# Gate scores of a routed layer: padded weights as the stationary side, in four column strips

## The edit

The gate's weights are padded from 8 to 32 columns and become the stationary side: each of the four feature blocks is loaded into a column strip of its own, and the block of `hT`, 256 tokens wide, moves past it. The four strips write four partial scores, 32 partitions each, to PSUM. ScalarE copies them to `strips`, and a second product (`gate_sum`) has that copy as the stationary side and a stack of four unit matrices, a new part of `const`, as the moving side: it sums the partial scores and turns them back to tokens on partitions. The sum of group g-1 is issued before the score of group g, and the copy of group g-1 before the copies of group g.

```diff
@@ -64,7 +64,8 @@
 CPERM = CFIRST + P
 CWIN = CPERM + P
 CBAD = CWIN + WQ
-CN = CBAD + 3
+CSUM = CBAD + 3
+CN = CSUM + 2 * H
 
 
 def shape_constants():
@@ -95,6 +96,7 @@
     side = np.where(wraps, -1.0, 1.0)
     c[:, CBAD], c[:, CBAD + 1], c[:, CBAD + 2] = 2 * centre, side, side * (reach ** 2 - centre ** 2)
     c[:, CONE] = 1.0
+    c[:, CSUM:CSUM + 2 * H] = (p % (2 * H))[:, None] == np.arange(2 * H)[None, :]
     c[:, CORD:CORD + E] = np.arange(E, 0, -1)[None, :]
     c[:, CTRI:CTRI + P] = p[:, None] < p[None, :]
     c[:, CIOTA:CIOTA + P] = p[None, :]
@@ -1362,7 +1364,9 @@
         s_done, a_done, n_done, w_done = m.count("s", 2), m.count("a", 2), m.count("n", 2), m.count("w", 3)
         row_done = m.count("row")
         x2_done, kept = m.count("x2"), m.count("kept")
-        Wg, wg_in = m.sb("Wg", [P, KC, E]), m.count("wg_in")
+        Wg, wg_in = m.sb("Wg", [P, KC, 2 * H]), m.count("wg_in")
+        strips = [m.sb(f"strip{j}", [P, GT]) for j in range(2)]
+        st_ps, st_cp = m.count("st_ps"), m.count("st_cp")
         by_rows = "p c n -> p (c n)"
         rows_in = [f[0]["q"], f[0]["k"], f[0]["v"], xs, h, x1[0], cT]
         rows_in = [b[:].rearrange("p a n -> p (a n)").rearrange("p (t d) -> p t d", t=TT) for b in rows_in]
@@ -1857,17 +1861,25 @@
                         last = nc.tensor.transpose(front.ps[:, tile % 3, c * P:(c + 1) * P], rows_h[g][:, j, c * P:(c + 1) * P], k["ident"])
                     last.then_inc(gt_ps.sem, 1)
 
+            def gate_sum(g):
+
+                pe.wait_ge(st_cp.sem, st_cp.at(g, 1))
+                for j in range(TT):
+                    at_ = (g * TT + j) * E
+                    mm = nc.tensor.matmul(front.ps[:, 3, at_:at_ + E], strips[g % 2][:, j * P:(j + 1) * P], const[:, CSUM:CSUM + E],
+                                          start=True, stop=True)
+                mm.then_inc(gs_ps.sem, 1)
+
             def gate_score(g):
 
                 if g == 0:
                     pe.wait_ge(wg_in.sem, wg_in.at(0, 16))
+                else:
+                    gate_sum(g - 1)
                 pe.wait_ge(gt_cp.sem, gt_cp.at(g * TT + TT, 0))
-                for j in range(TT):
-                    at_ = (g * TT + j) * E
-                    for c in range(KC):
-                        mm = nc.tensor.matmul(front.ps[:, 3, at_:at_ + E], hT[:, c, j * P:(j + 1) * P], Wg[:, c, :],
-                                              start=(c == 0), stop=(c == KC - 1))
-                mm.then_inc(gs_ps.sem, 1)
+                for c in range(KC):
+                    mm = nc.tensor.matmul(front.ps[c * 2 * H:(c + 1) * 2 * H, 3, P:P + GT], Wg[:, c, :], hT[:, c, :], start=True, stop=True)
+                mm.then_inc(st_ps.sem, 1)
 
             def group(t, last, has_prev=True):
                 n, i = t.next(), t.r
@@ -1970,6 +1982,7 @@
             gate_turn(7)
             gate_score(6)
             gate_score(7)
+            gate_sum(7)
 
         @block.scalar
         def _(act):
@@ -2023,9 +2036,15 @@
                 act.wait_ge(gvar.sem, gvar.at(b, 1))
                 nc.scalar.activation(grs[:, 0:n], gmv[:, 0:n, 1], ACT.Sqrt, bias=EPS).then_inc(gstd.sem, 1)
 
+            def gate_strips(g):
+                act.wait_ge(st_ps.sem, st_ps.at(g, 1))
+                if g >= 2:
+                    act.wait_ge(gs_ps.sem, gs_ps.at(g - 2, 1))
+                nc.scalar.activation(strips[g % 2][:], front.ps[:, 3, P:P + GT], ACT.Copy).then_inc(st_cp.sem, 1)
+
             def gate_copy(g):
                 if g:
-                    act.wait_ge(gs_ps.sem, gs_ps.at(g, 0))
+                    gate_strips(g - 1)
                 for j in range(TT):
                     tile = g * TT + j
                     act.wait_ge(gt_ps.sem, gt_ps.at(tile, 1))
@@ -2107,6 +2126,7 @@
             gate_deviation(3)
             gate_copy(6)
             gate_copy(NG - 1)
+            gate_strips(NG - 1)
 
 
 def running_sum(nc, chain, bufs, n):
@@ -2363,7 +2383,7 @@
 
     out["aWout_rows"] = np.repeat(v["L0_attn_W_out_init"][0].reshape(DI, KC, HQ, 1, HD).transpose(2, 3, 0, 1, 4), BG,
                                   axis=1).reshape(P, KC, HD)
-    out["gate"] = feature_blocks(v["L0_ffn_gate_w"].T)
+    out["gate"] = np.pad(feature_blocks(v["L0_ffn_gate_w"].T), ((0, 0), (0, 0), (0, 2 * H - E)))
     out["expert"] = v["L0_ffn_expert_w"].transpose(0, 2, 1).reshape(E, KC, P, D).transpose(0, 2, 1, 3)
     return {n: np.ascontiguousarray(w) for n, w in out.items()}
```

## What the kernel has to compute

```python
B, L, D, E = 64, 32, 512, 8
x = x + xattn(ctx, layernorm(x))
x = x + attn(layernorm(x))
h = layernorm(x)
scores = jnp.einsum('bsh,eh->bse', h, gate_w)            # gate_w: (8, 512)
chosen = jnp.argmax(scores, axis=-1)
onehot = jax.nn.one_hot(chosen, gate_w.shape[0], dtype=x.dtype)
expert_out = jnp.einsum('bsh,efh->bsef', h, expert_w)
x = x + h + jnp.einsum('bsef,bse->bsf', expert_out, onehot)
```

## Where the time went without the edit

| | before |
|---|---|
| median of 3 runs (lowest to highest) | 1106.15 us (1105.52 to 1107.12) |
| profiled execution | 1105.41 us, span 1103.6 us |
| TensorE busy | 991.9 us (90%) |
| VectorE busy | 715.0 us (65%) |
| ScalarE busy | 436.9 us (40%) |
| mean granted TensorE clock | 0.937 |
| gate scores on TensorE (L1868) | 128 products, first at 916.8 us, last at 974.0 us |
| VectorE idle before it copies the scores (L1722) | 9.6 us, released by L1868 |
| `gate_copy` (L2032) waiting for a score | 5.0 us, 2 times |

### One profiled run, no edit

How to read it: one execution, slowest core, us unless ns; L and a number is a source line. 1 busy time by engine, 2 the same in 40 slices (tenths; PEclk the granted TensorE clock), 3 DMA queues, 4 the chain that set the end, 5 groups by cost and what they waited for, 6 DMA issues and landing times. The chain is left out here.

```text
span 1103.6 us, 24083 instructions
## 1 busy us (share of the span) xinstructions
PE 991.9 (90%) x9852; PEld 697.8 (63%) x9852; DVE 715.0 (65%) x1643; ACT 436.9 (40%) x946; POOL 253.2 (23%) x305
## 2 busy tenths in 40 slices
PE   4999899999999849899999999999999868947997
PEld 4887455555565437586867768586767747744443
DVE  3575477677676846488787878788787858341332
ACT  1221255666756653342534434252434425201110
POOL 0457465565563400000000000000000000013553
PEclk9999999999999969899999999999999878756999
DMA  4374111101101010100101010010100212264441
GB/s 151 115 296 183 48 64 47 52 35 66 67 20 41 39 59 1 39 2 1 59 1 59 1 59 2 14 47 1 59 1 21 87 68 78 77 274 157 156 156 40
DMA packets 27824, 75.68 MB, mean 69 GB/s; under 512 B 4606, under 2 KB 9150, under 8 KB 25664
## 3 DMA queue, kind: packets, MB, share of 16 engines
q1 hardware_dynamic: 20256, 53.12, 13.4%
q0 software_dynamic: 5152, 12.59, 3.5%
q10 hardware_dynamic: 2304, 8.39, 1.9%
HBM read 56.79 MB, written 22.81 MB: 72 GB/s over the span
## 5 line engine op out<-in xcount | busy, mean ns | idle before, releaser
L1096 ACT ACTIVATE aw_cT<-aw_psum_av 32x256 f32<-32x256 f32 x128 | 80.3, 627 | 35.2 <-PE aw_psum_av L1017 34.1
L2293 PE MATMUL ex_psum_y<-ex_We,ex_gT 128*128 x184 | 85.1, 608 | 0.0
L617 POOL TENSOR_TENSOR aw_wtent<-aw_tent,aw_e 128x800 f32<-128x800 f32 x32 | 49.4, 1544 | 115.0 <-DVE aw_e L613 113.5
L1445 POOL COPY fw_x<-fw_x 128x1024 f32<-128x1024 f32 x4 | 4.2, 1039 | 297.3 <-DMA xh_scr<-fw_x 297.3
L1775 PE MATMUL fw_psum_front<-all_even,all_aWq 128*128 128x256 f32 x256 | 63.5, 398 | 7.0 <-PEq L245 7.0
L1775 PE MATMUL fw_psum_front<-all_even,all_aWk 128*128 128x256 f32 x256 | 61.2, 383 | 0.1
L1775 PE MATMUL fw_psum_front<-all_even,all_aWv 128*128 128x256 f32 x256 | 60.6, 385 | 0.0
L986 PE MATMUL ld_psum_kv<-all_xWv,er_c 128*128 128x512 f32 x128 | 59.9, 612 | 0.0
L488 PE MATMUL pj_psum_q<-pj_hT,pj_Wq 128*128 128x256 f32 x256 | 59.1, 391 | 0.0
L1775 PEld LDWEIGHTS fw_psum_front<-all_even,all_aWq 128*128 128x128 f32 x256 | 49.5, 198 | 14.7 <-issue 7.5
L1775 PE MATMUL fw_psum_back<-all_aWo,fw_oT 128*128 128x512 f32 x128 | 57.0, 599 | 0.0
(11 more groups left out here) (292 smaller groups left out, 2136.9 us busy)
## 6 DMA issues: line engine op xcount, KB each, us to landing
ex_We<-expert SPq DMA_DIRECT2D x1, 8192.0 KB, 22.8
er_craw<-ctx SPq DMA_DIRECT2D x8, 704.0 KB, 4.5
pj_x<-x_tok SPq DMA_DIRECT2D x8, 512.0 KB, 3.7
q_scr<-pj_QT ACTq DMA_DIRECT2D x8, 512.0 KB, 3.1
er_Qr<-q_scr SPq DMA_DIRECT2D x8, 512.0 KB, 3.4
c_scr<-aw_cT ACTq DMA_DIRECT2D x8, 512.0 KB, 3.3
all_wide<-c_scr SPq DMA_DIRECT2D x8, 512.0 KB, 5.1
all_wide<-x_lb SPq DMA_DIRECT2D x8, 512.0 KB, 5.7
```

The costliest lines, as they stand in the source:

```text
L617: return eng.tensor_tensor(self.wtent[:], self.tent[r][:], bc(self.e[:].rearrange("p u k -> p (u k)"), 2, self.wr), ALU.mult)
L1096: mm = nc.scalar.activation(cT[t.p][rows].rearrange("p c (q b) -> p b c q", b=BG)[:, 2 * j:2 * j + 2], ps_av[rows, :, :, hq * L:(hq + 1) * ...
L1445: nc.gpsimd.tensor_copy(x2[:], x1[t.p][:]).then_inc(kept.sem, 1)
L2293: mm = nc.tensor.matmul(ps_y[:, r % 2, :], gT[r % 2][:, c, :], We[:, bass.ds(which, 1), c, :].rearrange("p o d -> p (o d)"), start=(c == 0 ...
```

## A guess before measuring

The prediction took one chain through TensorE, with the gate scores in it, to bound the end of the recurrent stage. Its terms 1.7 + 1.6 + 0.4 + 0.4 = 4.1 us less gave 1102.0 us, range 1099.5 to 1105.0.

## Measured

Run time stayed within half a per cent, down by 0.34%.

The changed kernel takes 1100.87 us, the median of 11 runs (1099.42 to 1105.54), against 1105.52 us before in the same comparison (11 runs, 1103.88 to 1107.12). The ratio is 0.9966, with a 95% interval of 0.9952 to 0.998: 4.65 us less by the medians, 3.8 us by the ratio. The runs scatter over 6.1 us where those of before scatter over 3.2 us. They also fall into groups by the mean granted clock: six runs at 0.943 to 0.944 take 1099.42 to 1100.87 us, four at 0.934 to 0.937 take 1104.03 to 1105.54 us, and one at 0.940 takes 1102.28 us.

The account below looks back on a forecast made before the run.

Parts of the forecast that it names:

- The place: End of the recurrent stage from about 940 us: one chain through TensorE holding the gate scores; 4.1 us less in all.
- groups 6 and 7: Last two gate scores on the TensorE chain: 1.7 us less for group 6, 1.6 us less for group 7.
- groups 0 to 2: Early gate scores in the recurrence: they stand before waits for VectorE, so nothing is saved.
- The overlap of the strips: New gate score on TensorE: four products of 256 columns in four column strips overlap, 0.75 us at half clock.
- The sizes at half clock: New gate work on TensorE: 0.75 us for a score's four products, about 0.45 us for their sum (0.6 for group 7).
- each old score is 16 products: Old gate score on TensorE: 16 products of 8 columns, each with a fresh weight load, 3.42 to 3.58 us at half clock.
- the copy and its handovers: Added ScalarE copy of the strips, 256 columns: 0.45 us plus 0.1 us per handover, 0.65 us for group 7.
- The earlier normalisation: Last normalisation: group 4 frees TensorE and ScalarE earlier, so it can start sooner, 0.4 us less.
- Group 3: Its score saves 2.3 us on TensorE, but the next product waits for VectorE's masks: about 0.4 us less.
- the clock's rise: TensorE clock at the end of the recurrent stage: its rise from half to full stays where it is.
- The strongest way to the other side: Output projection: less TensorE work delays the clock's rise, half clock costs 7 us more, about 1109 us; slower 0.07 overall.

## Afterwards

### Why the prediction came out right, and which steps missed

The prediction was 4.1 us less, 1102.0 us. Measured were 1100.87 us in one set (ratio to before 0.9966) and 1103.6 us in another (0.9972); the mean of all 21 runs is 1102.42 us. The main cause of the gain is the shorter work of the late groups' scores on the chain at the end. The chain from the last output projection to the copy of the scores took 15.64 us before (6.06 and 9.58 us) and, at like clocks in the second trace of the change, 13.04 us after (5.33 and 7.71 us). With the new form in groups 4 to 7 alone the kernel has the ratio 0.9972, the same as the full change beside it, and this chain takes 12.37 us. With it in groups 0 to 3 alone the ratio is 0.999 (0.9968 to 1.0012), and the chain takes 16.40 us, none of it saved.

**The place.** The prediction held that only the scores of groups 6 and 7, the start of the last normalisation and a little of group 3 stand on the chain, and that groups 0 to 2 hide behind VectorE. The traces agree: the stretch with score 0, before VectorE's last `win_all`, took 20.63 us before and 20.62 after. Behind the score of group 2 TensorE waited 3.04 us for VectorE in both traces of the change and 0.49 us before, so that what this score saved (and what the clock gave there) turned into waiting. The stretch from the last normalised rows to the copy of the scores fell from 9.58 to 6.62 us, or to 7.71 us in a second trace, where its clock was as low as before.

**The overlap of the strips.** The prediction took four products in four column strips to overlap. They do: 0.64 us at full clock, where the same four products in one strip took 1.91 us in a kernel that differs in this (and in copying and summing 32 partitions only). The Trainium skill, in "TensorEngine Tiling (Array Packing)", section Theoretical Speedup, puts the bound for a dimension of 32 at four times; the rows give 1.91 / 0.64 = 3.0, which is below that bound.

**The sizes at half clock missed.** The prediction estimated 0.75 us for a score and 0.45 to 0.6 us for the sum. Measured were 1.08 and 1.02 us. The step that failed is "each old score is 16 products": it is 8 products, and each 32-bit product is recorded as two instructions. So a sum of two products has four instructions, some 0.9 us at the old pace of 0.22 us, and a score of four has eight. The pace of 0.034 us that the prediction read off is also that of one instruction of 128 columns: eight instructions with twice the columns at half the clock come to 8 x 0.034 x 4 = 1.09 us, and the score took 1.08. In return the copy and its handovers held TensorE for 0.50 us, not 0.65. For groups 6 and 7 the prediction gave 3.3 us; at like clocks the rows give 9.58 - 7.71 = 1.87 us.

**The earlier normalisation** was put at 0.4 us. It is 0.73 us (6.06 to 5.33 us), as TensorE starts the next transposes and ScalarE is free for the square root that much sooner. The clock was at 1.00 in this stretch before and after.

**Group 3** was put at 0.4 us, because the next product waits for VectorE's masks. The stretch fell from 16.08 to 15.42 us at an equal mean clock of 0.72, 0.66 us less.

These three, at like clocks, are 1.87 + 0.73 + 0.66 = 3.3 us. The ratio of 0.9966 is 3.8 us. So the terms missed by up to 1.4 us each, in both directions, and their sum by 0.8 us, less than the scatter. The place and the direction were foreseen; that the number lies so near the measured one is partly luck, as errors of opposite sign cancel in it, and the clock moves single runs by more than the whole gain.

**The clock missed.** The prediction took the clock's rise "to stay where it is" and what follows to move along unchanged. Neither holds. Two traces of the very same changed program have 0.73 and 0.85 in the stretch ahead of the masks (15.09 and 13.56 us), and 0.84 and 0.86 in the experts' stage (129.64 and 128.39 us). Runs at a mean clock of 0.943 to 0.944 take 1099.4 to 1100.9 us, those at 0.934 to 0.937 take 1102.2 to 1105.5 us. That is as large as the whole gain, and the prediction had no term for it. Eleven runs of before spanned 3.2 us and eleven of the changed kernel 6.1; in the next set 31 runs of before spanned 5.1 and ten of the changed kernel 5.4. Why the changed kernel's runs lie less close together is not settled. That TensorE's load before and in this part moves the clock is supported by three traces, though none shows how. With the scores in one strip, three times as long, the clock was 1.00 from 930.5 to 971.0 us, and the kernel had the ratio 0.9971 although its score and sum took no less than an old score (1.91 and 0.61 us against 1.95 at full clock). With 15 useless products put into TensorE's waits the clock in the two stretches up to the end of the projection was 0.89 and 0.88, against 0.73 and 0.72 in one trace without them and 0.85 and 0.78 in the other, and the scores were copied 3.87 and 2.37 us earlier from the same start. With 9 such products in the kernel before, the two clocks were 0.86 and 0.88 against 0.71 and 0.72. Over many runs the gain of the filling is not settled.

**The strongest way to the other side** was a later rise that leaves the output projection at half clock, 7 us more. It didn't come about: the projection took 7.26 us in one trace and 7.03 in another, against 7.10 before. In the first trace the rise came at about 954.4 us in place of 951.8, of which 1.94 us is the later start of that execution, but the projection itself began at 953.94 us there, so only its first half microsecond ran at half clock.

### What to carry to other kernels

Where a product has only a few output columns, make the narrow operand the stationary side and put the blocks of the contraction into separate column strips; they overlap, and a short second product sums and turns them. Count its instructions as this trace does, two for each 32-bit product, and weigh the extra copy and handovers: here 0.50 us of waiting behind the last score. When TensorE is relieved of work between waits, look at the granted clock of several executions before and after, since a second version that is slower on paper may take the same time at a higher clock.

### What the runs showed of the hardware

- A kernel with three times the TensorE time for each score (1.91 against 0.64 us at full clock) took the same total time, 1103.84 against 1103.6 us, at a mean granted clock of 0.949 against 0.937 (medians of ten runs each).
- One program, unchanged, has a granted clock of 0.934 in some executions and 0.944 in others, 5 us apart. The Trainium skill, in "TensorE: Matmul & The Clock Gate", section "What's actually happening", says that the monitor behind the clock runs on freely and is not reset when a kernel starts. The two traces of the changed kernel agree with that in that the clock changes at different points of the same program: counted from the same instruction, VectorE's second-last scaling of the row exponentials, it rises before the output projection after 44.3 us in one and after 40.4 us in the other.
- In the kernel before TensorE was recorded as busy for all of the 16.08 us from VectorE's last masks to its last residual, while its clock was at half for the first 9 us of them. In the one-strip kernel, recorded as busy for 12.19 of the 12.66 us of the same part, the clock was at full throughout.
- Each 32-bit product is recorded as two MATMUL instructions in these traces (a score of four products as x8, a filling of six as x12), a 32-bit transposition as one.
